# A two-layer graph network in one block: windows of 512 edges in all three edge stages, W2 of one layer folded into W1 of the next

### What does this kernel compute?

```python
def _L0_gnn_ref(x, src, dst, W1, b1, W2, b2):
    for l in range(2):
        agg = jax.ops.segment_sum(x[src], dst, num_segments=N_NODES)
        h = x + agg
        h = jnp.tanh(h @ W1[l] + b1[l])
        x = h @ W2[l] + b2[l]
    return x

def _L1_gnn_ref(h, edge_index, eW1, eb1, eW2, eb2, nW1, nb1, nW2, nb2):
    r, c = edge_index                       # src, dst
    edge_input = jnp.concatenate([h[r], h[c]], axis=1)
    m_ij = relu(relu(edge_input @ eW1 + eb1) @ eW2 + eb2)
    m_i = jax.ops.segment_sum(m_ij, r, num_segments=h.shape[0])
    agg = jnp.concatenate([h, m_i], axis=1)
    return h + (relu(agg @ nW1 + nb1) @ nW2 + nb2)

x = _layernorm(x + _L0_gnn_ref(x, src, dst, W1, b1, W2, b2))
x = _layernorm(x + _L1_gnn_ref(x, stack([src, dst]), ...))
```

### What does the change do?

- One block in place of four. Engines pass from stage to stage on semaphores alone; tiles of the stages share one arena in SBUF, the gather rings have 10 slots instead of 8 (`TEN`), and the fourth stage's loads of `h` and `hT` start when those are written, while its loads of `msum` wait for the last scatter-add.
- The third stage's sums go over four tiles (512 edges) instead of two, so its scatter-adds wait for one another once in four tiles.
- Gathers are spread over a stage by a schedule (`due`): 56, 18 and 38 tile gathers ahead of the first window's scatter-adds, then evenly, down to the last one or three windows.
- On chip the kernel makes W2[0] @ W1[1] and b2[0] @ W1[1] once. The second stage multiplies by that product and stores the result in `rec` and the sums; the third stage adds both and goes straight to the transpose and the tanh (the bias joins in the tanh), without its product with W1[1] and without the copies out of PSUM ahead of it.
- In the fourth stage nw2 is the stationary operand: two products of 512 columns give the transposed result on 64 partitions each, VectorE copies it out of PSUM, and four transposes turn it back.

The core of the diff (moved lines left out):

```diff
+def due(total, first, after):
+    span = WINS - 1 - after
+    return [min(total, first - (first - total) * u // span) for u in range(WINS)]
...
+            to_gather, done = due(TILES, 56, 1), 0          # first stage; then (TILES, 18, 3)
+            for u in range(WINS):
+                for k in range(done, to_gather[u]):
...
+                    gather(x, gat["s"], k, xs_all[:, k, :], g_in[b % TEN])
+                done = to_gather[u]
...
+                scatter_add(agg0, scat["d"], u, added0)
...
+            nc.tensor.transpose(bank[6][:, 0:P], w2bd[0][:, :], ident[:, :]).then_inc(fold_ps, 1)
+            pe.wait_ge(fold, 2)
+            nc.tensor.matmul(bank[6][:, P:2 * P], w2T[:, :], w1bd[1][:, :], start=True, stop=True)
+            nc.tensor.matmul(bank[6][:, 2 * P:3 * P], b2w[:, :], w1bd[1][:, :],
+                             start=True, stop=True).then_inc(fold_ps, 1)
...
+        def gpsimd_third(pool):
+            records_complete(pool)
+            carry_waits(pool)
+            to_gather, done = due(2 * TILES, 38, 3), 0
+            for u in range(WINS):
+                for k in range(done, to_gather[u]):
+                    a, q = divmod(k, ES)
...
+                    gather(rec, gat["sd"[q % 2]], a * G + q // 2, rg[:, a % TEN, q, :], g_in[a % TEN])
+                done = to_gather[u]
...
+                    pool.wait_ge(addedm, u * (16 * WIN))
+                pool.wait_ge(v3, u + 1)
+                carry_waits(pool)
+                scatter_add(msum, scat["s"], u, addedm)
...
-                            nc.tensor.matmul(bank[5][:, 0:EW], w1bd[1][:, :], zeT[:, t % 2, :],
-                                             start=True, stop=True).then_inc(w1e_ps, 1)
...
-                            nc.tensor.matmul(bank[1][:, :], w1bd[1][:, :], zdT[:, t % 2, :],
-                                             start=True, stop=True).then_inc(w1d_ps, 1)
...
-                            nc.scalar.copy(zeT[:, t % 2, :], bank[4][:, 0:EW]).then_inc(zeT3, 1)
...
-                            nc.scalar.copy(zdT[:, t % 2, :], bank[0][:, :]).then_inc(zdT3, 1)
...
-                            for r in range(ROWS):
-                                place = (1 - r % 2) * 512 + r // 2 * P
-                                last = nc.tensor.matmul(bank[4 + a % 2][:, r * D:(r + 1) * D],
-                                                        hidN[:, a % 2, place:place + P], nw2[:, :],
-                                                        start=True, stop=True)
-                            last.then_inc(on_ps, 1)
+                    for q in range(4):
+                        last = nc.tensor.transpose(bank[6 + a % 2][:, q * P:(q + 1) * P],
+                                                   onT[:, a % 2, q * P:(q + 1) * P], ident[:, :])
+                    last.then_inc(on_ps, 1)
...
+                    for s in range(2):
+                        last = nc.tensor.matmul(bank[4 + a % 2][(1 - s) * D:(2 - s) * D, :], nw2[:, :],
+                                                hidN[:, a % 2, s * 512:(s + 1) * 512], start=True, stop=True)
+                    last.then_inc(onT_ps, 1)
...
+                    nc.vector.tensor_copy(onT[:, o % 2, :], bank[4 + o % 2][:, :]).then_inc(onT5, 1)
```

More of the change, by code:

```diff
@@ L27 @@
 MAGIC = 1597463007.0
-assert TILES % WIN == 0 and TABLE >= N + G * P and TABLE + SPARE >= PAD_ROW + P and LAST_PARTS * ROWS == N - (STEPS - 1) * CHUNK
+W_DMAS = 25
+NEWTON = 11
+assert TILES % WIN == 0 and TABLE + SPARE >= PAD_ROW + P and LAST_PARTS * ROWS == N - (STEPS - 1) * CHUNK
 assert ZDMAS * P * ZCOLS == TABLE * D
-DEEP = 8
 FOUR = 4
+SIX = 6
+TEN = 10
+ARENA = 37888
+ES = 2 * G
+EW = ES * D
+SS = ROWS + ES
 def here(t):
@@ L77, in gnn_kernel @@
         rec_chunks = rec[0:TABLE, :].rearrange("(c p r) w -> c p r w", p=P, r=ROWS)
+        lists = {"s": (src, rows_src), "d": (dst, rows_dst)}
+        full = (TILES - 1 - P) * P
         def chunk_of(table, t):
@@ L81, in chunk_of, with window_rows @@
             return table[t * CHUNK:t * CHUNK + n * ROWS, :].rearrange("(p r) d -> p (r d)", p=n)
-        def window_rows(rows, first, count):
-            return rows[first:first + count, :].rearrange("t e -> (t e)").partition_broadcast(P)
+        def window_rows(n, u):
+            return lists[n][1][u * WIN:(u + 1) * WIN, :].rearrange("t e -> (t e)").partition_broadcast(P)
         def by_row(a):
@@ L101, in gnn_kernel @@
         b1c = sb("b1c", [P, 2])
[L102 removed]
+        w2T = sb("w2T", [P, P])
+        w12 = sb("w12", [P, P])
+        b2c = sb("b2c", [P, 1])
+        b2w = sb("b2w", [P, P])
+        b12r = sb("b12r", [P, D])
         b2m = sb("b2m", [P, D])
@@ new lines, in gnn_kernel @@
+        first = Area(0)
+        xs_all = first.tile(TILES, D)
+        zeros = first.tile(ZCOLS)
+        idx_rows = {n: first.tile(2, P).bitcast(i32) for n in "sd"}
+        idx_rowf = {n: first.tile(2, P) for n in "sd"}
+        away = {n: first.tile(TILES) for n in "sd"}
+        diff = first.tile(P).bitcast(i32)
+        sparei = first.tile(WIN).bitcast(i32)
+        spare = first.tile(WIN)
+        seen = first.tile(WIN, WIN * P)
+        cnt = {n: first.tile(WIN) for n in "sd"}
+        move = {n: first.tile(WIN) for n in "sd"}
@@ new lines, in gnn_kernel @@
+        second = first
+        as_ring = second.tile(TEN, G, D)
+        ye = second.tile(2, G * D)
+        yeT = second.tile(2, P)
+        hidE = second.tile(2, P)
+        ue = second.tile(2, WIN, D)
+        xin = second.tile(FOUR, 512)
+        ain = second.tile(FOUR, 512)
+        yd = second.tile(2, 512)
+        ydT = second.tile(2, 512)
+        hd = second.tile(2, 512)
+        xcen = second.tile(512)
+        xsum = second.tile(ROWS)
+        xmean = second.tile(ROWS)
+        recs = second.tile(FOUR, ROWS, 2 * D)
@@ new lines, in gnn_kernel @@
+        third = Area(0)
+        rch = third.tile(FOUR, ROWS, WIDE)
+        rg = third.tile(TEN, ES, WIDE)
+        third_rest = Area(third.at)
+        ze = third_rest.tile(2, EW)
+        zd = third_rest.tile(2, 512)
+        the = third_rest.tile(2, EW)
+        thd = third_rest.tile(2, 512)
+        rese = third_rest.tile(2, EW)
+        resd = third_rest.tile(2, 512)
+        sqe = third_rest.tile(2, EW)
+        sqd = third_rest.tile(2, 512)
+        ss = third_rest.tile(2, SS)
+        veps = third_rest.tile(SS)
@@ new lines, in gnn_kernel @@
+        half = third_rest.tile(SS).bitcast(i32)
+        root = third_rest.tile(4, SS)
+        square = third_rest.tile(SS)
+        factor = third_rest.tile(SS)
+        he = third_rest.tile(2, EW)
+        hrow = third_rest.tile(FOUR, 512)
+        heT = third_rest.tile(2, EW)
+        hTs = third_rest.tile(FOUR, 512)
+        hide = third_rest.tile(2, G * P)
+        me = third_rest.tile(2, WIN * D)
+        hmT = third_rest.tile(SIX, 1024)
+        xin5 = third_rest.tile(SIX, 512)
+        fourth = Area(0)
@@ L124, in gnn_kernel @@
+        ain5 = fourth.tile(SIX, 512)
+        hidN = fourth.tile(2, 1024)
+        base = fourth.tile(FOUR, 512)
+        res = fourth.tile(FOUR, 512)
+        sq = fourth.tile(2, 512)
+        fin = fourth.tile(2, 512)
+        onT = fourth.tile(2, 512)
+        ssum = fourth.tile(2, ROWS)
+        vep = fourth.tile(FOUR, ROWS)
+        std, rt, sqr, fac, rstd = (fourth.tile(2, ROWS) for _ in range(5))
+        assert fourth.at <= third.at
         turns = sem("turns")
-        g_in = ring("g_in", DEEP)
+        g_in = ring("g_in", TEN)
@@ L127, in gathered @@
         def gathered(stage, t):
[L128 to L131, removed]
+            each = (G, G, ES)
+            return 16 * (sum(each[:stage]) * uses(t % TEN, TEN) + each[stage] * turn(t, TEN))
+        idx_in, rows_out, w_clear, w_in = (sem(n) for n in ("idx_in", "rows_out", "w_clear", "w_in"))
@@ L138, in pair, with equal_pairs @@
             return eq[:, slot, at:at + P]
-        def equal_pairs(n, slot, rows, first, count, eq_ready):
-            for i in range(count):
+        def equal_pairs(n, u, some):
+            for i in some:
                 at = i * (i + 1) // 2 * P
-                last = nc.vector.tensor_scalar(eq[:, slot, at:at + (i + 1) * P], rows[:, 0:(i + 1) * P],
-                                               col[n][:, first + i:first + i + 1], None, ALU.is_equal)
-            last.then_inc(eq_ready, 1)
@@ L147, in window_sums @@
[L147 to L151, removed]
-            return last
-        def scatter_add(table, index, first, count, slot, added):
-            for j in range(count):
+                last = nc.vector.tensor_scalar(eq[:, u % 2, at:at + (i + 1) * P], rowbc[n][:, u % 2, 0:(i + 1) * P],
+                                               col[n][:, u * WIN + i:u * WIN + i + 1], None, ALU.is_equal)
@@ new lines, in gnn_kernel, with sync_second @@
+        LEAD2 = 3
+        def sync_second(sp):
+            for t in range(-LEAD2, STEPS + 1):
+                a = t + 3
+                if here(a) and a % 2 == 1:
```

(131 more changed lines are left out.)

1571 lines of the change are left out of this document (688 added, 883 removed).

### What does the profiler show before the change?

One profiled execution on the slowest core, in us unless ns is written; L12 is line 12 of the kernel. 1 busy time (PEld: TensorE's weight loads), 2 busy tenths in 40 slices (PEclk: granted clock), 3 DMA queues, 4 the chain that ended last, 5 costly groups with the idle time before them and its releaser, 6 DMA issues. The chain is left out here.

```text
span 2730.0 us, 37655 instructions
## 1 busy us (share of the span) xinstructions
PE 1802.1 (66%) x10294; PEld 1412.7 (52%) x10294; DVE 1577.8 (58%) x5225; ACT 948.4 (35%) x2060; POOL 1864.1 (68%) x1479
## 2 busy tenths in 40 slices
PE   0533333331677777777457877777777777799998
PEld 0533333331456566566335655555555555577776
DVE  1733433440576667676446666667666666355555
ACT  0000000000222222222125455555544544577776
POOL 7688888866588888888667778777777774122222
PEclk9999999999988888888779899999989988899999
DMA  9966666672677787788557777777767774888886
GB/s 382 288 161 149 136 138 154 139 161 14 174 195 200 207 198 203 194 201 209 139 161 202 202 204 205 201 207 205 200 199 198 203 211 116 240 271 271 271 268 192
DMA packets 503681, 537.04 MB, mean 197 GB/s; under 512 B 224254, under 2 KB 344844, under 8 KB 501684
## 3 DMA queue, kind: packets, MB, share of 16 engines
q1 hardware_dynamic: 382864, 437.57, 51.1%
q0 software_dynamic: 116032, 70.74, 19.2%
q10 hardware_dynamic: 4580, 26.32, 2.4%
HBM read 308.89 MB, written 225.55 MB: 196 GB/s over the span
## 5 line engine op out<-in xcount | busy, mean ns | idle before, releaser
L150 PE MATMUL bank<-xs_all,eq 128*128 128x64 f32 x980 | 220.7, 422 | 398.9 <-ACT vout L296 261.3
L150 PEld LDWEIGHTS bank<-xs_all,eq 128*128 128x128 f32 x980 | 212.7, 331 | 407.1 <-issue 398.3
L156 POOL DMA_INDIRECT msum<-vout,scat_s x196 | 321.1, 1638 | 123.4 <-issue 62.2
L156 POOL DMA_INDIRECT agg<-vout,scat_d x196 | 321.1, 1638 | 96.4 <-issue 58.4
L156 POOL DMA_INDIRECT rec<-vout,scat_sum x196 | 321.9, 1642 | 80.5 <-issue 57.1
L143 DVE TENSOR_SCALAR eq<-rowbc_d,col_d 128x128 f32<-128x128 int32 (+3 forms) x392 | 129.4, 406 | 324.4 <-issue 227.1
L1095 POOL TENSOR_TENSOR fin<-res,rstd 128x512 f32<-128x512 f32 x98 | 102.1, 1042 | 304.0 <-DVE rstd L968 275.5
L161 POOL DMA_INDIRECT as_ring<-agg,gat_s x196 | 203.3, 1037 | 67.9 <-issue 56.7
L161 POOL DMA_INDIRECT rg<-rec,gat_s x196 | 204.0, 1041 | 65.9 <-issue 59.1
L161 POOL DMA_INDIRECT xs_all<-in_x_dram,gat_s x196 | 191.9, 979 | 64.9 <-issue 52.4
L161 POOL DMA_INDIRECT rg<-rec,gat_d x196 | 194.7, 993 | 59.7 <-issue 55.1
(11 more groups left out here) (138 smaller groups left out, 4728.3 us busy)
## 6 DMA issues: line engine op xcount, KB each, us to landing
rch<-rec SPq DMA_DIRECT2D x98, 768.0 KB
rec<-recs SPq DMA_DIRECT2D x98, 512.0 KB
agg<-zeros ACTq DMA_DIRECT2D x14, 1792.0 KB
rowbc_d<-rows_dst SPq DMA_DIRECT2D x98, 256.0 KB
rec<-zeros SPq DMA_DIRECT2D x98, 256.0 KB
msum<-zeros SPq DMA_DIRECT2D x98, 256.0 KB
ain<-agg SPq DMA_DIRECT2D x98, 256.0 KB
h<-hrow SPq DMA_DIRECT2D x98, 256.0 KB
```

Of the source, the lines that this page charges most:

```text
L150: last = nc.tensor.matmul(psum[:, j * D:(j + 1) * D], pair(slot, i, j), values(i), start=(i == j), stop=(i == count - 1))
L156: nc.gpsimd.indirect_dma_start(table, bass.IndirectOffsetOnAxis(ap=index[:, first + j:first + j + 1], axis=0), vout[:, slot, j, :], None, ...
```

### How fast was the old version?

| | before |
|---|---|
| median of 3 runs | 2737.7 us (2736.96 to 2740.16) |
| profiled execution, span | 2731.96 us, 2730.0 us |
| PE busy | 1802.1 us (66%) |
| PEld busy (weight loads) | 1412.7 us (52%) |
| DVE busy | 1577.8 us (58%) |
| ACT busy | 948.4 us (35%) |
| POOL busy | 1864.1 us (68%) |
| HBM | 196 GB/s over the span |
| granted TensorE clock, mean | 0.932 |

### What happened to the run time?

Run time went up by 2.9%.

| | before | after |
|---|---|---|
| median of 8 runs each | 2737.33 us (2728.43 to 2742.41) | 2816.19 us (2806.86 to 2823.5) |
| span of the profiled execution | 2730.0 us | 2812.6 us |
| granted TensorE clock, mean | 0.932 | 0.863 |
| start to first gather of the third stage | 1359.1 us | 1339.5 us |
| third stage, first gather to end of its last scatter-add | 962.3 us | 1081.2 us |

The ratio is 1.0288, with an interval of 1.0268 to 1.0308: the change made the kernel slower by 2.9%. The three stretches at the foot of the table are read from the timelines of GpSimd. The first two stages with their boundaries gained 20 us, the fourth stage with the last boundary 17 us, and the third stage lost 119 us.

A forecast was written before the change was run, and what follows sets the result against it. The prediction took GpSimd's indirect transfers to bound the three edge stages and TensorE the fourth. From 2738 us it took 97 us of GpSimd idle time and 15 us in the fourth stage: about 2625 us, range 2575 to 2690.

The forecast's parts named there:

- GpSimd is the bound, so the smaller work of the third stage buys next to nothing; what can go is GpSimd's idle time: Three edge stages: GpSimd's transfers, about 2,140 us, are all issued again; less TensorE and ScalarE work directly buys next to nothing.
- the sign: Whole kernel: the change makes it faster, chance 0.94; the same 0.02, slower 0.04.
- Longer lead and spread gathers take 35 us of the third stage's waits: Third stage: spread gathers, a longer lead and no block ends save 35 us of GpSimd's idle time.
- 54 us of waits for the sums: Third stage: GpSimd's idle time waiting for the sums before the change, 54 us, counted among what can go.
- 27 us from the first stage and 10 to 13 us from each of three boundaries: First stage and three stage boundaries: less GpSimd idle time, about 97 us together with the third stage's 35 us.
- If the two 512-column products overlap, the fourth stage saves 30 us; counted 15: Fourth stage, bound by TensorE: overlap, held slightly likelier, saves about 30 us over 98 steps; 15 us of gain counted.
- 3.5: Fourth stage: a step falls from 3.89 to 3.5 us if the two 512-column products overlap, costing about 0.87 us.
- a loss of 43: Fourth stage: without overlap of the two 512-column products a step costs 4.33 us and the stage loses 43 us.
- slightly likelier: Fourth stage: the chance given in words to the two 512-column products overlapping rather than not.
- 2,140: Edge stages: four sets of gathers and three of scatter-adds on GpSimd come to about 2,140 us of the span.
- The other side that the prediction named: No overlap and lower TensorE clock in the fourth stage, boundary waits staying: about 2755 us; chance of slower 0.04.

### Why was the prediction wrong?

The main cause of the 79 us lost: in the third stage the engines that make GpSimd's sums became slower than GpSimd. Before, GpSimd's own work was 9.1 of a step's 9.4 us, and between 1450 and 2250 us the profile has it wait for ScalarE's copy of the sums only five times (total us, times, longest us):

```profile
POOL msum L156 <- ACT vout L797: 11.5, 5, 2.8
```

After, its own work was the same, but it stood waiting some 3 us in every window of two steps (median 3.1), and a step took 10.6 us. The stage grew from 962 to 1081 us, and GpSimd's idle time before its scatter-adds from 123.4 to 243.1 us. The change did this in two ways: without the third stage's first layer TensorE was granted a lower clock, and with windows of 512 edges the sums were signalled only after a row of eight gathers had ended.

**"GpSimd is the bound, so the smaller work of the third stage buys next to nothing; what can go is GpSimd's idle time": this step failed, and with it the sign.** GpSimd was the bound before; but the missing first layer did not buy nothing, it cost. Taking only that layer's products and copies out of the kernel before made it 54 us slower (2786.3 against 2732.3 us, one run), 51 us of them in this stage. With less to do TensorE was granted 0.82 of the clock in place of 0.93, and the products left in the chain got longer (394 ns, not 275 ns). The proof is the opposite: in the kernel after with 256-edge windows in the third stage, products that nobody reads, put where the layer had been, raised the clock from 0.82 to 0.97, brought the product from 395 back to 275 ns, the step from 9.96 to 9.10 us and the time from 2751.6 to 2672.1 us.

**"Longer lead and spread gathers take 35 us of the third stage's waits" failed too: the waits grew.** They were read from 54 us of waits for the sums, but 13.1 us of these were the first window's and 28.9 us came at the stage's end, when the gathers were done; only the 11.5 us above lay between. And the 512-edge window cost: with 256-edge windows in the third stage, gathers in fours, and all else there as in after, the time was 2751.6 us against 2816.2 us, 64.6 us less, 60.6 of them in the stage. Lead was not the matter: with the scatter-adds one window later the time was 2828.6 us. Nor was the clock alone: with 512-edge windows the idle products raised it from 0.74 to 0.84, and GpSimd still waited 3.2 us a window, in 2808.4 us.

What these waits hang on is the row of eight gathers. In the five kernels that have it the signal that a window's sums are done never came while the gathers ran, but 1.3 to 1.5 us (medians) after the last, up to 5.5 us after the sums had ended by the records; with gathers in fours and sums in every step it came within 0.3 us of that end. As long as this holds, a window takes GpSimd's 18 us of work and these 3 us, 21 us in all, at a clock of 0.84 as at 0.74. Over 49 windows that is some 114 us more than two steps of before (18.8 us), nearly all that the stage lost. The same windows with two scatter-adds and four gathers, twice a window, took 32 us off (2784.1 us); six products instead of ten changed the time by 8 us. So the row of eight is shown to be a part of the window's cost; why the signals wait for its end is not shown, and how the rest of the 60.6 us divides stays open. A 512-edge window with the layer kept was not run either.

**"27 us from the first stage and 10 to 13 us from each of three boundaries" was right in kind and too large.** To the first gather of the third stage the sum would have been 47 to 53 us; it was 19.6 us. The first stage's scatter-adds ran 17.6 us shorter (592.5 to 574.9 us), but began 4.8 us later, behind the longer lead. GpSimd's gaps at the first two boundaries fell by 6.2 and 3.9 us (8.54 to 2.36 us and 6.45 to 2.57 us). But behind the first boundary GpSimd still waits 13.22 us for the first sums of the next stage (13.62 us before): that is the way of the data, and no block end.

**"If the two 512-column products overlap, the fourth stage saves 30 us; counted 15" was right on the mechanism.** They take 1.01 us. The step is 3.76 us and not 3.5, since the pair was taken as 0.87 us and the step's first transposes as 0.44 us, which are 1.01 and 0.59 us. From the last scatter-add to the end 16.6 us were saved. That the counted 15 us fit is luck: a mean of 15 between a gain of 30 and a loss of 43 needs a chance of 0.8, not "slightly likelier", and 98 steps of 0.39 us less are 38 us, not 30. By its own rows the transfers of GpSimd come to some 2,180 us, not 2,140; neither slip touches the sign.

By the profiles the parts close. In the third stage the layer alone, taken out of the kernel before, added 51 us (962 to 1014), the rest of the change with 256-edge windows 7 us (to 1021), the 512-edge windows 60.6 us (to 1081); less 19.6 and 16.6 us elsewhere that is 82.7 us, and the spans differ by 82.6 us. In another order the parts are not the same: putting work back on TensorE gave 80 us with 256-edge windows and between nothing and 16 us with 512-edge ones. The other side that the prediction named (no overlap, lower clock in the fourth stage, boundaries that stay) was not what happened; a lower clock in the third stage was not thought of.

### What carries over to other kernels?

That one engine is the bound does not make work on another engine free to remove or to regroup. Here GpSimd's own work was 9.1 of a step's 9.4 us and it hardly waited, which does not say how much room the engines that feed it had; taking work from TensorE used it up. Such work can cost time when its loss lowers the granted clock for the products that stay in a chain; a run with idle products in the same place tells within one trial, as long as they stand where TensorE waits anyway.

A wait that stays the same when the clock rises (3.1 us at 0.74, 3.2 us at 0.84) hangs on something else: look at when its signal came, and at what had just ended. A window that suits some stages can cost in one where sums, long rows of gathers and a long chain share the step (64.6 us here): choose it stage by stage.

### What did the runs show of the hardware?

- The granted clock of a stretch followed what TensorE did there: 0.50 where it did nothing (1350 to 1360 us of before), 0.93 in the third stage with the layer, 0.82 without, 0.97 with idle products and steps of 9.1 us, 0.74 with 512-edge windows. The total of TensorE's waits for VectorE does not tell 0.82 from 0.74 (of 800 us without the layer, 148.0 us with 256-edge windows and 147.5 us with 512-edge ones); the longest of these waits were 2.6 and 4.1 us. The Trainium skill says in "TensorE: Matmul & The Clock Gate", Part 1, that "the default state is throttled, and activity releases the throttle"; these runs agree. Busy time hides it: TensorE was busy 583 us of 800 in after and 580 us in the fastest run, for 3,182 and 3,708 records.
- Two products into the two PSUM halves overlapped: 1.01 us, where two full-width ones took 1.72 us.
- While GpSimd issued the last of eight gathers in a row, TensorE's signals hardly came: in 166 such rows of five kernels, 13 during the seventh and eighth gather and the first us behind them, and 516 in the second us. In one step the semaphores of four pieces of TensorE's work came within 0.15 us, up to 5.4 us after the records have the first of them end. VectorE's signals went on through these rows. Gathers in fours took 32 us off the kernel after. The cause is open.
